# Mixture of experts on one core: the router's logits computed with experts on partitions

### What does this kernel compute?

```python
xf = x.reshape(-1, d_)                                   # 4096 x 256, after a layernorm
probs = jax.nn.softmax(xf @ router_w + router_b, axis=-1)   # 4096 x 64
tw, ti = jax.lax.top_k(probs, K)                         # K = 8
tw = tw / jnp.sum(tw, axis=-1, keepdims=True)
def body(acc, p):
    W1, B1, W2, B2, e = p
    h = jax.nn.silu(xf @ W1 + B1) @ W2 + B2
    cw = jnp.sum(jnp.where(ti == e, tw, 0.0), axis=-1)
    return (acc + cw[:, None] * h, None)
...
return (routed + shared).reshape(b_, s_, d_)
```

### What was edited?

The six matmuls of `project3` now make the logits with the experts on 64 partitions and the 512 tokens as columns. ScalarE copies them to SBUF. After hidden chunk 1 TensorE turns them back to tokens with four transposes, into the other half of `turn_ps`. VectorE starts the router (`centre`) from there, and does so behind chunk 1, not chunk 0.

```diff
+        logits_by_expert = ln.xn[0:E, 2:4, :].rearrange("p a n -> p (a n)")
...
                     pe.wait_ge(ln.lo_ready, count(i + 1))
-                    for t in range(TT):
-                        for k in range(KC):
-                            mm = product3(nc, turn_ps[:, 0, t * E:(t + 1) * E],
-                                          [v[:, k, t * P:(t + 1) * P] for v in ln.cut[0]],
-                                          [v[:, k, :] for v in rw], k == 0, k == KC - 1)
-                    mm.then_inc(logit_done, 1)
+                    project3(nc, turn_ps[0:E, 0, :], rw, ln.cut[0], slice(0, E)).then_inc(logit_done, 1)
                     for c in range(HEAD):
                         hidden(i, c)
+                        if c == 1:
+                            pe.wait_ge(logit_copied, count(i + 1))
+                            alone(pe, pe_passed)
+                            for t in range(TT):
+                                mm = nc.tensor.transpose(turn_ps[:, 1, t * E:(t + 1) * E],
+                                                         logits_by_expert[:, t * P:(t + 1) * P], K["ident"][0:E, 0:E])
+                            mm.then_inc(logit_turned, 1)
                         if c >= LAG:
                             output(i, c - LAG)
...
                 def head(i, finish):
+                    act.wait_ge(logit_done, count(i + 1))
+                    nc.scalar.copy(logits_by_expert, turn_ps[0:E, 0, :]).then_inc(logit_copied, 1)
                     for c in range(HEAD):
                         chunk(i, c)
...
                     if step == "centre":
-                        dve.wait_ge(logit_done, count(i + 1))
+                        dve.wait_ge(logit_turned, count(i + 1))
                         nc.vector.tensor_tensor(
-                            logits[:, :, :], turn_ps[:, 0, 0:TT * E].rearrange("p (t e) -> p t e", t=TT),
+                            logits[:, :, :], turn_ps[:, 1, 0:TT * E].rearrange("p (t e) -> p t e", t=TT),
                             r_bias[:, :].unsqueeze(1).to_broadcast([P, TT, E]), ALU.add).then_inc(logit_ready, 1)
...
                 def head(i, finish):
                     chunk(i, 0)
+                    chunk(i, 1)
                     router(i, "centre")
-                    for c in range(1, HEAD):
+                    for c in range(2, HEAD):
                         chunk(i, c)
```

More of the change, by code:

```diff
@@ L1794, in moe_blocks @@
                 "pool_passed"))
-        sp_passed = sem("sp_passed")
+        sp_passed, logit_copied, logit_turned = sem("sp_passed"), sem("logit_copied"), sem("logit_turned")
         shares_stored = sem("shares_stored", from_zero=True)
```

### What does the profiler show before the change?

The page is one execution under the profiler, slowest core; times in us unless marked ns, Lnnn a source line. Parts: engine busy times, 40 slices in busy tenths (PEclk is TensorE's granted clock), DMA queues, the critical chain, the costliest instruction groups (busy, mean ns, idle before and its releaser), DMA issues. The chain is left out here.

```text
span 4583.8 us, 107739 instructions
## 1 busy us (share of the span) xinstructions
PE 4338.3 (95%) x36307; PEld 2678.2 (58%) x36307; DVE 3556.6 (78%) x4059; ACT 3062.9 (67%) x5552; POOL 911.3 (20%) x1768
## 2 busy tenths in 40 slices
PE   6599999999999999999999978999988799999999
PEld 5244444444444444444444437888867678888887
DVE  5699999999999999999999976565544655555554
ACT  2188888888888888887888865444455454444444
POOL 5211111211211212111111110000001222222222
PEclk8699999999999999999999989999988899999999
DMA  5410200200202001002112122000010522222222
GB/s 186 97 19 13 30 13 13 31 13 13 31 13 31 13 13 31 13 13 63 43 32 50 33 69 70 28 28 27 14 37 14 182 81 83 86 84 84 88 88 89
DMA packets 237634, 225.10 MB, mean 49 GB/s; under 512 B 129024, under 2 KB 197552, under 8 KB 236096
## 3 DMA queue, kind: packets, MB, share of 16 engines
q1 hardware_dynamic: 195840, 142.47, 12.8%
q0 software_dynamic: 41344, 76.61, 5.5%
HBM read 174.67 MB, written 60.36 MB: 51 GB/s over the span
## 5 line engine op out<-in xcount | busy, mean ns | idle before, releaser
L824 DVE TENSOR_REDUCE PM<-A 128x2 f32<-128x1024 f32 x2092 | 2456.2, 1221 | 112.9 <-PE A L713 79.8
L801 ACT ACTIVATE PR<-SB 128x512 f32<-128x512 f32 x4100 | 2121.2, 602 | 361.2 <-PE SB L726 349.5
L746 PE MATMUL PV<-PR,VH 128*32 128x256 f32 x16384 | 1292.6, 386 | 1.5 <-issue 1.5
L713 PE MATMUL A<-QST,KA 48*128 48x512 f32 x4184 | 1192.1, 475 | 59.8 <-DMA QF<-QFD 34.2
L746 PEld LDWEIGHTS PV<-PR,VH 128*32 128x32 f32 x16384 | 432.1, 110 | 553.4 <-issue 367.1
L713 PEld LDWEIGHTS A<-QST,KA 48*128 48x128 f32 x4184 | 426.1, 186 | 518.8 <-issue 412.7
L726 PE MATMUL SB<-KST,QST 50*128 50x512 f32 x3075 | 686.0, 410 | 0.1
L726 PEld LDWEIGHTS SB<-KST,QST 50*128 50x128 f32 x3075 | 386.1, 186 | 205.9 <-ACT PR L801 202.9
L734 PE MATMUL SB<-KF,QF 99*32 99x512 bf16 x4100 | 414.5, 384 | 6.3 <-issue 4.1
L2066 DVE TENSOR_TENSOR m_h_lo<-m_h,m_h_hi 128x512 fp32r<-128x512 f32 x320 | 221.4, 692 | 251.0 <-ACT m_h_hi L1974 251.0
L1974 ACT CAST m_h_hi<-m_h 128x512 fp32r<-128x512 f32 x320 | 187.9, 587 | 259.0 <-DVE m_h L2063 257.0
(11 more groups left out here) (278 smaller groups left out, 5677.6 us busy)
## 6 DMA issues: line engine op xcount, KB each, us to landing
m_shares<-CW POOLq DMA_DIRECT2D x512, 128.0 KB, 2.9
QST<-QS SPq DMA_DIRECT2D x54, 256.0 KB, 8.8
KST<-KS SPq DMA_DIRECT2D x402, 32.0 KB, 1.8
QS<-parts SPq DMA_DIRECT2D x16, 512.0 KB, 5.1
KS<-parts SPq DMA_DIRECT2D x16, 512.0 KB, 5.0
m_x<-X SPq DMA_DIRECT2D x16, 512.0 KB, 4.0
moe_w_lo<-W SPq DMA_DIRECT2D x16, 512.0 KB, 10.1
KF<-KFD SPq DMA_DIRECT2D x402, 16.0 KB, 1.8
```

The source lines that it names most:

```text
L713: return nc.tensor.matmul(A[:, u % 2 * 2 + e, :], keys, QST[rows, slot, j * TB:(j + 1) * TB], start=True, stop=True)
L746: mm = nc.tensor.matmul(PV[at:at + 2 * HD, 0:HB], VH[:, slot, e, c, :], PR[:, (2 * c + e) % P_SLOTS, b * HB:(b + 1) * HB], start=(c == 0), ...
L801: nc.scalar.activation(PR[:, v % P_SLOTS, :], SB[:, s_bank(v), :], ACT.Exp, scale=SCALE).then_inc(s_free, 1)
L824: nc.vector.tensor_reduce(PM[:, par, :, i, j:j + 1], A[:, u % 2 * 2:u % 2 * 2 + 2, :], AX.X, ALU.max).then_inc(a_free, 1)
```

### What were the times without the change?

| | |
|---|---|
| median of 3 runs (lowest to highest) | 4578.8 us (4578.25 to 4579.61) |
| the profiled execution: its own time, its span | 4585.69 us, 4583.8 us |
| mean granted clock of TensorE | 0.968 |
| TensorE (PE) busy, share of the span | 4338.3 us, 95% |
| weight loads (PEld) | 2678.2 us, 58% |
| VectorE (DVE) | 3556.6 us, 78% |
| ScalarE (ACT) | 3062.9 us, 67% |
| GpSimd (POOL) | 911.3 us, 20% |

### What was expected?

The prediction took TensorE to bound the kernel where the change acts. Seven steady blocks at 0.8 us (5.6 us) plus 1.4 us in the first block gave 7 us, hence 4572 us, range 4566 to 4577.

### What happened to the run time?

The kernel needs nearly the same time, 0.19% less.

| | before | after |
|---|---|---|
| median of 17 runs each (lowest to highest) | 4582.78 us (4578.23 to 4590.13) | 4574.65 us (4566.37 to 4579.04) |
| ratio to before, 95% interval | | 0.9981 (0.9973 to 0.9988) |
| span of the profiled execution | 4583.8 us | 4574.8 us |
| the last stage in it, first logit matmul to the end | 960.40 us | 950.97 us |

The kernel is faster by 8.1 us, 0.19%. Against the earlier median of before, 4578.8 us, the measured time is 4.15 us lower; the ratio, whose runs stand side by side, is the better figure.

A forecast was written before the change was run, and what follows sets the result against it.

The forecast's parts named there:

- A steady block gains 0.8 us: Last stage on TensorE: 2.60 us of old logits removed, 1.40 of new matmuls and 0.41 of transposes added, 0.8 us gained.
- The copy and the later centring cost nothing: ScalarE's 0.6 us copy runs during hidden chunks 0 and 1; centring behind chunk 1 leaves TensorE's 0.93 us stop unchanged.
- The first block gains perhaps 1.4 us: First block: ScalarE waits 5.36 us for the first hidden chunk, TensorE at low clock; shorter logits bring perhaps 1.4 us.
- The stated length of a block: Last stage: a steady block was said to take 79.26 us, with TensorE busy 78.33 us of them.
- The strongest way to a slower time: Longer round delays ScalarE's exponentials and the shares; stop grows 2 us in eight blocks, about 4588 us; slower: 0.06.
- The sum: Whole kernel: 5.6 us from seven steady blocks plus 1.4 from the first block, 7 us or 0.15% faster.

### Why was the prediction right, and which of its terms was off?

**The cause of the outcome.** The kernel became 0.19% faster (ratio 0.9981, 0.9973 to 0.9988) because TensorE, which paces the mixture-of-experts stage, spends less time on the logits. It shows in each of the eight blocks, but most in the first, where TensorE still runs at its low clock. In the two profiled executions, one of each kernel, the last stage is 9.43 us shorter: 3.50 come from the first block and 4.7 from the logits of the other seven, 0.67 each; shorter stops for a DMA give 1.65 more, and the end of the last block takes 0.45 back. With the logits made twice in the new form the stage took 963.70 us, against 950.97 with the change and 960.40 without. With VectorE's changed order alone, and the old logits, it took 960.60 us: nothing comes from the order.

**A steady block gains 0.8 us, from 2.60 - 1.40 - 0.41: the mechanism held, the transposes were sized too small.** The six matmuls of 512 columns took 1.39 us for the 24 of 64 columns that took 2.60, so that term held to 0.01. The four transposes cost 0.59 us and not 0.41: they begin 0.10 us later than a matmul in their place would, and the second matmul behind them is 0.49 us later still. Against that the old logits too had a slow entry into the next chunk, 0.08 us. 2.60 + 0.08 - 1.39 - 0.59 = 0.70 us; the trace has 0.67, over the stretch from the logits to the turning of the weights (20.17 and 19.50 us). In seven blocks that is 4.7 us, not 5.6.

**The copy and the later centring cost nothing: held in the steady blocks, not shown in the first.** In a steady block the copy of 0.58 us was done 2 us before the transposes wanted it. The stop of TensorE at chunk 8, which ends the round through the router and two DMAs, was 0.59 to 0.93 us in the six steady blocks before and 0.63 to 0.97 after, so it did not grow. In the first block the copy waits 1.95 us for the logits and holds a load of ScalarE's function table, 1.28 us, back behind it. ScalarE then worked without idle time up to the cast on which a new stop of TensorE, 0.49 us, hangs. All three kernels with the new form in the first block have such a stop (0.45 to 0.60 us), and none of the three with the old form. The prediction did not have this; no run took the copy away by itself, so what it costs there is open.

**Part of the gain between the two traces is none of the logits'.** Of the 9.43 us, stops at chunk 8 are 1.65 (6.56 and 4.91 us in seven blocks), 1.24 of them in the last block (1.83 and 0.59). Over the profiles of all six kernels that stop did not follow the last block's own form: with the old form put back in the first block alone it was 1.69 us, and with the new form in the first block alone 0.56. It was 1.58 to 1.83 us in the three whose first block has the old logits and 0.56 to 1.11 in the three whose first block has the new ones. Whether that is chance or an effect of the first block is not shown.

**The first block gains perhaps 1.4 us: the term that was off, by more than double.** The prediction gave no working for it. The block gained 3.50 us. With the change in the first block alone it took 125.02 us; with the change in all blocks but the first 128.69, against 124.85 and 128.35 with and without the change. Two things add up. At the low clock the old logits took 5.11 us (3623.40 to 3628.51) and the new ones 2.59 (3623.83 to 3626.42), so 2.52 us, more by itself than the 1.4 put down for the whole block. And the clock rose earlier: with the old logits both hidden chunks behind them ran almost wholly at the low clock, 5.04 us (3628.51 to 3633.55), with the new ones near the full clock, 2.9 us (3626.42 to 3629.36). Of the 4.6 us, 0.6 go to the transposes and 0.5 to the new stop that hangs on ScalarE; 3.5 remain. This split is read from the two traces; no run separated the clock from the shorter logits. The kernel with the logits made twice comes nearest: its first logits took 4.12 us and its clock rose as early, but its stops in that block were longer by 1.4 us, and the block was 1.10 us shorter than before.

**The rise of the clock belongs to the form of the logits.** In three profiles with the old form in the first block (before, the changed order alone, the first block put back) the granted clock came to 1.00, by the first matmul at the full pace, 9.9, 9.4 and 9.8 us behind the first logit matmul; in three with the new form (after, the logits twice, the first block alone in the new form) at 3.0, 3.0 and 3.0 us. TensorE was busy in all of that time in both. Ahead of it the six were alike: TensorE had been idle for 16.0 to 16.2 us and then made eight transposes, and the clock had been low since 17.4 to 18.0 us ahead of the first logit matmul. The prediction named the low clock, but not that its rise could move.

**The stated length of a block was wrong.** The prediction gave 79.26 us for a steady block; that window began with a block and ended inside it. A block takes 117.7 us. The figure was used only for the share in which TensorE is busy, which for the whole block is 116.91 of 117.84 us, 99.2%, so the reading that TensorE bounds it stands, and no term of the sum hung on it.

**The strongest way to a slower time, a later router and a longer stop, did not come about.** The prediction priced it at a stop grown by 2 us in each block, about 4588 us. In a steady block TensorE made no stop between the first chunk and the turned weights, and the router's exponential on ScalarE began 8.96 us behind the first logit matmul, where it had begun 9.65 us behind it.

**The sum was closer than its terms, and that is luck.** It said 7 us, and 8.1 were measured; the seven blocks brought 0.9 us less than forecast and the first block 2.1 more. The stated time of 4572 us was counted from the earlier median before, 4578.8 us; in the runs side by side the kernel before took 4582.78 us, so the time of 4574.65 us came out 2.65 us above it although the gain was larger.

### What carries over to other kernels?

A small projection whose output has fewer columns than rows can cost TensorE less with the large side as columns, even where the result has to be turned back: here six matmuls of 512 columns and four transposes cost 2.0 us, and 24 matmuls of 64 columns 2.7. Price such transposes by what the matmuls behind them lose too, not by their own time. Where a stage begins on an idle TensorE, read the granted clock there first: what is saved while it is low counts nearly double (a matmul of 512 columns took 0.43 us there and 0.23 at the full clock), and the form of the first matmuls can decide how long it stays low. Look too at what an added instruction holds back behind it on its own engine, as the copy held back the table load here. And check that a window taken for one turn of a loop begins and ends on the same instruction.

### What did the runs show of the hardware that was not expected?

- Matmuls of 64 columns followed each other every 0.11 us at the full clock and every 0.21 us at the low one, matmuls of 512 columns every 0.23 and 0.43 us: an eighth of the columns took half the time. Each of the narrow ones has a load of 128 columns beside it, whose own record is 0.19 us long at the full clock and 0.33 us at the low one. The Trainium skill ("TensorE: Matmul & The Clock Gate", section "LDWEIGHTS (loading the stationary operand)") gives the time of a weight load in ns as its number of columns divided by 1.2, which for 128 columns is an estimate of 107 ns. The pace of 0.11 us at the full clock is near that estimate; the records of the loads and the pace at the low clock are not. No run here varied the columns of the loads of the narrow matmuls.
- With 24 matmuls of 64 columns first, TensorE was busy without a gap for 9.4 to 9.9 us before the granted clock rose from the level of 1.2 GHz to that of 2.4 GHz, of which the last 4.3 to 4.8 were matmuls of 512 columns; with those from the start it rose after 3.0 us. The time until the rise differed by a factor of three between two forms that both kept TensorE busy.
- The stages ahead of the change moved by up to 10.8 us between profiles of kernels that are alike there: the first logit matmul began between 3612.99 and 3623.83 us in six profiles. Differences of a few us are better read from the stage than from the whole time.
